# Four transformer blocks on eight cores: the feed-forward is taken one sequence at a time, the modulation is kept as rows and spread by DMA, and clears and turns change places

## The diff under test

- `up`, `gelus` and `down` work on one sequence (128 columns) instead of two (256). In a slot the order is now `up(g, 0)`, `flip_rows(g, 1, 1)`, `down(g, 0)`, `up(g, 1)`, all in the slot of group g itself, with `down(g, 1)` in the next one behind its second scores. `flip_max` of the next group closes the slot. VectorE subtracts the maxima, adds the residual and takes statistics ahead of the second sequence's maxima.
- `gates_of`, and `shifts_of` of layers 1 to 3, are replaced by `rows_of`: the modulation as rows of 4 partitions, in slot 0. `spread_gates` writes rows to DRAM and reads them back on 128 partitions; `spread_mods` reads shifts and scales back as columns. Layer 0 keeps its columns of shifts.
- The clears of `w_ada_rem` go (its tiles have 17 rows), those of `w_h_rem` on GpSimd wait for `h1_ready1`, those of `qk_pad` and `max_pad` go to ScalarE.
- In the last layer's flow the DVE transposes of the values come behind those of queries and keys and behind parts of the other work.
- `keep_at_work` and `hold` add transposes whose result nobody reads: 38 at the start in place of 32, 12 and 6 behind it, and 43 in the last slot.

```diff
 FCM = [128, 128, 128, 128, 64]
-FC_PIECES = ((0, 2), (2, 4), (4, 5))
+FC_PIECES = ((0, 4), (4, 5))
 FP = len(FC_PIECES)
...
         w_o_rem = [sb(f"w_o_rem{l}", [128, DIM]) for l in range(LAYERS)]
         w_f2 = [sb(f"w_f2{l}", [128, FCT, DIM]) for l in range(LAYERS)]
         w_ada = [sb(f"w_ada{l}", [128, 6 * DIM]) for l in range(LAYERS)]
-        w_ada_rem = [sb(f"w_ada_rem{l}", [128, 6 * DIM]) for l in range(LAYERS)]
+        w_ada_rem = [sb(f"w_ada_rem{l}", [REM + 1, 6 * DIM]) for l in range(LAYERS)]
         mod_main = sb("mod_main", [128, LAYERS, 4, SEQS])
...
+        rows_dram = nc.dram_tensor("rows_dram", [LAYERS, SEQS, 6 * DIM], F32, kind="Internal").ap()
+        gates_dram = nc.dram_tensor("gates_dram", [LAYERS, SEQS, 2 * DIM], F32, kind="Internal").ap()
...
         def need_modulation(eng, g, i, b):
             need(eng, ("t1_done", "t2_done")[i], g, b)
-            eng.wait_ge(setup["mods_kept"], 2 * (2 * layer_of(g) + i + 1))
+            eng.wait_ge(setup["mods_kept"], 2 * (i + 1) if layer_of(g) == 0 else 4 + 2 * layer_of(g))
...
                 cols = slice(0, 6 * DIM) if l else (slice(0, 2 * DIM), slice(2 * DIM, 6 * DIM))[part]
                 done = setup["ada_rest" if part else f"ada{l}"]
                 eng.dma_start(w_ada[l][:, cols], t[f"ada{l}"][0:128, cols]).then_inc(done, 16)
-                if l == 0:
-                    eng.wait_ge(setup["ada_rows_clear"], 1)
-                else:
-                    eng.wait_ge(setup["rows_clear"], 2 * l - 1)
-                eng.dma_start(w_ada_rem[l][0:REM + 1, cols], t[f"ada{l}"][128:DIM + 1, cols]).then_inc(done, 16)
+                eng.dma_start(w_ada_rem[l][:, cols], t[f"ada{l}"][128:DIM + 1, cols]).then_inc(done, 16)
...
+            def spread_gates(l):
+
+                eng.wait_ge(setup["rows_kept"], 2 * l + 1)
+                at = mod_rows[:, l, :].rearrange("s (w k n) -> s w k n", w=2, k=3)[:, :, 2, :]
+                eng.dma_start(gates_dram[l].rearrange("s (w n) -> s w n", w=2), at).then_inc(setup[f"gates_out{l}"], 16)
+                eng.wait_ge(setup[f"gates_out{l}"], 16)
+                eng.dma_start(gates[:, l, :, :].rearrange("p s n -> p (s n)"),
+                              gates_dram[l].rearrange("s n -> (s n)").partition_broadcast(128)).then_inc(setup[f"gates_in{l}"], 16)
+
+            def spread_mods(l):
+
+                eng.dma_start(rows_dram[l], mod_rows[:, l, :]).then_inc(setup[f"mods_out{l}"], 16)
+                eng.wait_ge(setup[f"mods_out{l}"], 16)
+                for i in range(2):
+                    for w in range(2):
+                        at = (3 * i + w) * DIM
+                        for to, n0, n1 in ((mod_main, 0, 128), (mod_last, 128, DIM)):
+                            eng.dma_start(to[:, l, 2 * i + w, :], rows_dram[l][:, at + n0:at + n1].rearrange("s n -> n s"),
+                                          allow_slow_non_contiguous=True)\
+                               .then_inc(setup[f"mods_in{l}"], 16)
...
             load_ada(0, 1)
             load_ada(1)
             load_late(0)
+            load_ada(2)
             load_main(0, 1)
-            for l in range(1, LAYERS):
-                if l > 1:
-                    load_ada(l)
-                load_main(l, 0)
-                load_late(l)
-                load_main(l, 1)
+            spread_gates(0)
+            load_ada(3)
+            load_main(1, 0)
+            load_late(1)
+            load_main(1, 1)
+            spread_gates(1)
+            spread_mods(1)
+            load_main(2, 0)
+            load_late(2)
+            load_main(2, 1)
+            spread_gates(2)
+            spread_mods(2)
+            load_main(3, 0)
+            load_late(3)
+            load_main(3, 1)
+            spread_gates(3)
+            spread_mods(3)
...
             def clear_weights():
                 for l in range(1, LAYERS):
-                    eng.memset(w_ada_rem[l][:, :], 0.0).then_inc(setup["rows_clear"], 1)
                     eng.memset(w_h_rem[l][:, :], 0.0).then_inc(setup["rows_clear"], 1)
...
             def clear_rest():
                 eng.memset(oT_rem[:, :], 1.0).then_inc(setup["ones"], 1)
                 eng.memset(gelu[:, FCT - 1, :], 1.0).then_inc(setup["ones"], 1)
+                eng.memset(h2T_rem[:, :], 1.0).then_inc(setup["h2_ones"], 1)
...
             for b in range(GB):
                 rstd_of(0, 0, b)
+            eng.wait_ge(S["h1_ready1"], 2)
             clear_weights()
             clear_rest()
...
+            def clear_pads():
+                eng.wait_ge(setup["tables"], 1)
+                for b in range(GB):
+                    eng.activation(qk_pad[b][:, :, :].rearrange("p s n -> p (s n)"),
+                                   table_use[:, 0:1].broadcast_to([128, 2 * PADDED]), ACT.Copy).then_inc(setup["pads_clear"], 1)
+
+            def clear_maxima():
+                for b in range(GB):
+                    eng.activation(max_pad[b][:, :], table_use[:, 0:1].broadcast_to([128, PADDED]), ACT.Copy)\
+                       .then_inc(setup["maxes"], 1)
...
+            def keep_rows(l, part):
+                eng.wait_ge(setup["rows_done"], max(0, 2 * l - 1) + part + 1)
+                if l:
+                    to, n = mod_rows[:, l, part * 3 * DIM:(part + 1) * 3 * DIM], 3 * DIM
+                    eng.activation(to, bank_of(f"RW{l}{part}")[0:SEQS, 0:n], ACT.Copy).then_inc(setup["rows_kept"], 1)
+                else:
+                    to = mod_rows[:, 0, :].rearrange("s (w k n) -> s w k n", w=2, k=3)[:, :, 2, :]
+                    eng.activation(to, bank_of("RW00")[0:SEQS, 0:2 * DIM].rearrange("s (w n) -> s w n", w=2), ACT.Copy)\
+                       .then_inc(setup["rows_kept"], 1)
...
-                eng.wait_ge(setup["gates_kept"], SEQS)
+                eng.wait_ge(setup["gates_in0"], 16)
...
-            def gelus(g, pieces):
-                if not ok(g):
+                need(eng, "fc2_done", g - 1, b)
                 if g == 0:
                     eng.wait_ge(setup["ones"], 4 * GB + 2)
-                for piece in pieces:
+                for piece in range(FP):
                     t0, t1 = FC_PIECES[piece]
-                    need(eng, "fc1_done", g, piece)
+                    need(eng, "fc1_done", g, b * FP + piece)
                     m = FCM[t0]
-                    eng.activation(gelu[0:m, t0:t1, :].rearrange("p t n -> p (t n)"),
-                                   bank_of(f"F{piece}")[0:m, 0:(t1 - t0) * GT], GELU[layer_of(g)])\
+                    src = bank_of(f"F{b}{piece}")[0:m, 0:(t1 - t0) * TOK].rearrange("p (t n) -> p t n", n=TOK)
+                    eng.activation(gelu[0:m, t0:t1, b * TOK:(b + 1) * TOK], src, GELU[layer_of(g)])\
                        .then_inc(S["gelu_ready"], 1)
             load_x((0,))
             load_gains()
             load_x((1,))
             c_exps()
+            clear_pads()
+            eng.activation(table_use[:, 1:2], table_use[:, 0:1], ACT.Ln, bias=1.0).then_inc(setup["log_table"], 1)
             modulated(0, 0)
...
                 guess_roots(0, b)
-            for s in range(SEQS):
-                keep_gates(0, s)
+            keep_rows(0, 0)
+            clear_maxima()
             for b in range(GB):
...
             for g in range(NG):
                 P, N = g - 1, g + 1
-                gelus(P, (0, 1, 2))
                 if g:
                     first_use("exp_table", g, ACT.Exp)
                 else:
-                    keep_gates(1, 0)
+                    for l in (1, 2):
+                        keep_rows(l, 0)
+                        keep_rows(l, 1)
                 exponentials(g, 0, (0, 1, 2, 3))
-                if g == 0:
...
                     bend_gates()
                 copy_o(g, 1)
                 queries(N, 0)
-                mixed_values(N, 0)
                 copy_oT(g, 1)
                 queries(N, 1)
+                mixed_values(N, 0)
+                modulated(g, 1)
                 mixed_values(N, 1)
-                modulated(g, 1)
-                for l, s in SLOT_GATES.get(g, ()):
-                    keep_gates(l, s)
+                if g == 0:
+                    keep_rows(3, 0)
+                    keep_rows(3, 1)
                 first_use("gelu_table", g, GELU[layer_of(g)])
-            gelus(NG - 1, range(FP))
+                for b in range(GB):
+                    gelus(g, b)
...
-            def clear_pads():
-                for b in range(GB):
-                    eng.memset(qk_pad[b][:, :, :], 0.0).then_inc(setup["pads"], 1)
-                    eng.memset(max_pad[b][:, :], 0.0).then_inc(setup["maxes"], 1)
-                eng.wait_ge(setup["pads"], GB)
+            def mark_key_rows():
+                eng.wait_ge(setup["pads_clear"], GB)
                 for b in range(GB):
                     units = qk_pad[b][:, 1, :].rearrange("p (h r) -> p h r", r=ROWS)
                     eng.memset(units[:, :, MAX_ROW:MAX_ROW + 1], 1.0).then_inc(setup["pads"], 1)
```

(163 more changed lines are left out.)

43 lines of the change are left out of this document (15 added, 28 removed), and 10 rows, old and new, of tables (BANK, b).

## The computation

```python
ada = silu(c) @ w_ada + b_ada
shift_a, scale_a, gate_a, shift_f, scale_f, gate_f = jnp.split(ada, 6, axis=-1)
x = x + gate_a[:, None, :] * _attn(_modulate(_ln(x), shift_a, scale_a), w_qkv, b_qkv, w_proj, b_proj)
h = _modulate(_ln(x), shift_f, scale_f)
h = jax.nn.gelu(h @ w_fc1 + b_fc1, approximate=True) @ w_fc2 + b_fc2
return x + gate_f[:, None, :] * h
# _modulate(x, shift, scale) = x * (1.0 + scale[:, None, :]) + shift[:, None, :]
```

## The kernel as it stood

| | |
|---|---|
| time, median of 3 | 324.2 us |
| the profiled execution | 323.08 us, span of its slowest core 321.5 us |
| spans of the cores | 311.3 to 321.5 us |
| mean granted TensorE clock of the cores | 0.882 to 0.908 |
| PE busy | 253.6 us (79%) |
| DVE, ACT, POOL busy | 160.8, 122.7, 30.3 us |
| the chain that ended last | PE 56%, DVE 19%, issue 13%, ACT 7% |

### One profiled run, no edit

One profiled execution on the slowest core, in us unless ns is written; L12 is line 12 of the kernel. 1 busy time (PEld: TensorE's weight loads), 2 busy tenths in 40 slices (PEclk: granted clock), 3 DMA queues, 4 the chain that ended last, 5 costly groups with the idle time before them and its releaser, 6 DMA issues.

```text
span 321.5 us, 7935 instructions; the slowest of 8 cores (311.3 to 321.5 us)
## 1 busy us (share of the span) xinstructions
PE 253.6 (79%) x2512; PEld 191.3 (59%) x2512; DVE 160.8 (50%) x462; ACT 122.7 (38%) x292; POOL 30.3 (9%) x70
## 2 busy tenths in 40 slices
PE   6297988486998899889979998888569884696556
PEld 6255865365866586668557756675357643584344
DVE  5846662754826472647364526473553535541321
ACT  1014035522463346344734353446123361234221
POOL 5700010022101010101000101010000100000000
PEclk9759779769999999999999869999657897799859
DMA  2676510000000000000000000000000000000000
GB/s 41 197 176 174 151 52 3 0 2 1 3 3 0 2 3 0 2 3 3 0 2 3 2 1 2 0 3 2 0 2 2 2 0 2 0 3 20 1 0 19
DMA packets 7089, 7.10 MB, mean 22 GB/s; under 512 B 1253, under 2 KB 5890, under 8 KB 7050
## 3 DMA queue, kind: packets, MB, share of 16 engines
q1 hardware_dynamic: 5930, 6.31, 7.6%
q10 hardware_dynamic: 1120, 0.30, 0.4%
HBM read 6.31 MB, written 0.29 MB: 21 GB/s over the span
## 4 chain that ended last, share of the span: by engine, by line
PE 56%; DVE 19%; issue 13%; ACT 7%; DVEq 2%; DMA 1%; ACTq 1%; POOLq 0%; POOL 0%; SPq 0%
PE E_bank L1081 7%; PE S_bank L1003 7%; PE E_bank L1082 6%; PE S_bank L1025 5%; PE E_bank L967 4%; PE E_bank L947 4%; PE E_bank L968 4%; PE E_bank L1094 3%; PE E_bank L978 3%; PE E_bank L1040 3%; DVE normed L692 3%; DVE max_pad L775 2%; PE E_bank L1065 2%; DVE x L813 2%; DVE stats L668 2%
## 5 line engine op out<-in xcount | busy, mean ns | idle before, releaser
L775 DVE TENSOR_REDUCE max_pad<-S_bank 128x4 f32<-128x512 f32 x64 | 41.5, 682 | 37.2 <-PE S_bank L1003 37.2
L522 ACT ACTIVATE probs<-S_bank 128x512 f32<-128x512 f32 x64 | 34.5, 597 | 38.2 <-PE S_bank L1025 38.2
L375 POOL TENSOR_TENSOR rstd<-var,neg_half 128x1 f32<-128x1 f32 x32 | 17.5, 548 | 275.7 <-DVE var L682 202.8
L1081 PE MATMUL E_bank<-h2T,w_h 128*128 128x256 f32 (+1 forms) x80 | 28.6, 443 | 9.7 <-DVE h2T L704 9.7
L554 ACT ACTIVATE gelu<-E_bank 128x512 f32<-128x512 f32 (+1 forms) x24 | 12.6, 524 | 50.3 <-PE E_bank L1082 50.3
L810 DVE TENSOR_TENSOR gated<-E_bank,gates 128x144 f32<-128x144 f32 x32 | 9.7, 303 | 41.0 <-PE E_bank L1066 31.7
L1025 PE MATMUL S_bank<-qT,kT 32*128 32x128 f32 x512 | 24.1, 299 | 5.5 <-DVE qT L783 5.4
L1082 PE MATMUL E_bank<-h2T_rem,w_h_rem 128*128 128x256 f32 (+1 forms) x80 | 26.7, 419 | 0.0
L1025 PEld LDWEIGHTS S_bank<-qT,kT 32*128 32x128 f32 x512 | 20.7, 197 | 8.8 <-issue 7.7
L1081 PEld LDWEIGHTS E_bank<-h2T,w_h 128*128 128x128 f32 (+1 forms) x80 | 15.2, 207 | 14.9 <-issue 12.1
L1003 PE MATMUL S_bank<-kT,qT 32*128 32x128 f32 x512 | 22.8, 321 | 0.0
(11 more groups left out here) (123 smaller groups left out, 419.1 us busy)
## 6 DMA issues: line engine op xcount, KB each, us to landing
w_ada<-in_ada SPq DMA_DIRECT2D x3, 432.0 KB
w_f<-in_f_w SPq DMA_DIRECT2D x4, 288.0 KB
w_h<-in_h_w SPq DMA_DIRECT2D x4, 288.0 KB
w_h<-in_h_w SPq DMA_DIRECT2D x4, 216.0 KB
x<-in_x ACTq DMA_DIRECT2D x2, 144.0 KB, 6.6
w_ada<-in_ada SPq DMA_DIRECT2D x1, 288.0 KB
w_o<-in_o_w SPq DMA_DIRECT2D x4, 72.0 KB
out_x<-x SPq DMA_DIRECT2D x4, 72.0 KB, 1.6
```

What stands on the lines that cost most here:

```text
L375: eng.tensor_tensor(rstd[i][:, b:b + 1], var[i][:, b:b + 1], neg_half[:, 0:1], ALU.pow)\
L522: eng.activation(probs[b][:, j, :], S_bank[j][:, :], ACT.Exp, scale=float(HD) ** -0.5)\
L775: eng.tensor_reduce(max_pad[b][:, :].rearrange("p (c r) -> p c r", c=CH)[:, :, j * ROWS + MAX_ROW], S_bank[j][:, :].rearrange("p (c k) -> ...
L1081: eng.matmul(o, w_h[l][:, cols], h2T[:, :], start=True, stop=False)
```

## A guess before measuring

It took the kernel as bound by PE and a chain crossing PE, DVE and ACT in each slot. Opening, slots, last layer and end summed as 324.2 - 10 - 10 - 4 - 4 = 296 us, range 286 to 309.

## Measured

The kernel now needs 5.0% less time.

The changed kernel took 308.6 us (median of 4 runs, 305.25 to 310.44) against 324.25 us of the kernel before. The ratio is 0.950, with a 95% interval of 0.940 to 0.960. In some executions the cores of one die run longer at a lower clock: medians are of all runs, ratios leave such runs out, and where a profile has such a die only the other die is read.

The account below looks back on a forecast made before the run.

Parts of the forecast that it names:

- The opening: Before slot 0: with clears later and gates and shifts off the way, first scores near 22 instead of 32.34 us: -10 us.
- The slots: Seven slots: feed-forward by sequence fills waits and frees the shifted scores from both down-projections; 1.5 us each, -10 us.
- the two closed waits: In each slot: the first feed-forward matmul's 1.22 us for the second sequence's h2T, and another wait after the scores.
- may win back more clock: Whole kernel: PE may run at a higher clock than before; named as a pull on the sum, without a size.
- The narrower matmuls: Matmuls made narrower by the change may pay for their weight loads: a few us more, not in the sum.
- The last layer: Values' turns go off the way of output transposes, which waited 1.76 us and more: 2 us in two slots, -4 us.
- The end: Behind the last slot: feed-forward by sequence and at full clock, where it started at 309.92 at half clock: -4 us.
- The rival, the spread in pieces of four bytes: Layers 1 to 3: over 2,000 pieces a layer; if late for slot 1, engines stand, near 330 us; slower overall 0.05.

## Looking back

### Why the prediction was right about the direction, and where one of its terms failed

The prediction put the time at 296 us, the range at 286 to 309 and the chance of faster at 0.91. The kernel went from 324.25 to 308.56 us, so the direction was right, but the likeliest time lay 12.6 us too low. The range held by 0.4 us, which is luck: two of the four runs lay above it, and a gain of 28 us had been forecast where 15.7 came. Point by point:

**The opening: right in kind, six to eight tenths in size.** It forecast that the normalised tile no longer stalls against GpSimd's clears, that queries, keys and values run at full clock, and that the first scores start 10 us earlier, near 22 us. The stall did go (5.41 us on five of eight cores and 1.62 on the others before, 0.3 on all after), and the first matmul pair went from 1.78 to 0.96 us. The first scores start 7.5 us earlier on the slowest core (32.3 to 24.9) and 6.0 on the mean of the cores (29.5 to 23.5).

On the slowest cores the three parts of this term read as follows. The matmuls of queries, keys and values start 3.4 us earlier where 5.3 was forecast (16.70 to 13.34), as they now waited 1.43 us for the weights' remainder. They take 3.0 in place of 5.9 us, the 3 us forecast. Behind them the way to the first scores went only from 9.8 to 8.6 us. The prediction had read twelve us there, ten of them shifts and gates; the trace of before has 9.8, and 6.9 of them shifts and gates (22.59 to 29.51). And on this core the transposes of queries and keys then ran at half clock.

Up to the first division of attention sums in slot 0 the mean gain is 8.2 us. With the clears put back early the first scores came 1.3 us later, and the kernel took 311.3 in place of 308.6 us, with intervals that touch. Without the added transposes the first scores came 2.0 us later (25.5). With the feed-forward put back for both sequences they came no later, but the first division came 2.7 us later. What is left of the gain is put down to the shifts and gates that went off the way, and no run shows that by itself.

**The slots: the term that failed.** It gave 1.5 us to each of seven slots, 10 us in all, for the two closed waits, with the removed modulation work mostly counted inside. The waits did close, but step 0 (from slot 0 to slot 1) grew from 41.2 to 41.8 us, and the four steps from slot 1 to slot 5 (each from the start of the first sequence's division in one slot to that in the next, mean over the cores) went from 127.0 us in all to 126.8. The missing part is TensorE's clock. Before, the gates' and shifts' matmuls stood in TensorE's waits, and the granted clock there was 1.00, 1.00, 0.98 and 0.95. The change took them out, made a new wait ahead of the shifted scores, and the clock became 0.92, 0.95, 0.91 and 0.90. In the changed kernel one such step took 30.6 us at clock 1.00 and the next 32.3 at 0.89, both on its slowest core:

```profile
116.50:147.10 30.60, 26.84 (x308) 20.58 (x308) 16.30 (x47) 14.60 (x36) 2.19 (x4) 1.00 0.01 2
147.10:179.40 32.30, 29.20 (x308) 22.73 (x308) 16.18 (x45) 14.41 (x35) 2.19 (x4) 0.89 0.01 2
```

(A window each: length, busy us and count of PE, PEld, DVE, ACT, POOL, then the clock, the DMA share and GB/s.) With 14 useless transposes in the new wait the clock was 1.00 in all four steps, they took 30.4 to 30.6 us, 121.8 in all, and the kernel 299.0 us. That is 1.3 us a step less than the kernel before, near the 1.5 forecast: the waits' price was about right at full clock, and the clock, which the sum put at nothing here, took back 5.0 of the 5.2 us (126.8 against 121.8). Some 0.7 us a step of it is the order by sequence, by a comparison at equal clock that is not quite clean (30.4 with 14 transposes a slot, against 31.1 for both sequences at once with 26). The remark that TensorE "may win back more clock" came true at both ends and was the reverse in the middle. VectorE's longer list ahead of the shifted scores does not explain it: with its maxima put first, exponentials came 1.4 us earlier behind the subtraction (5.1 against 6.5), and the kernel took 306.5 us, the same within the interval.

**The narrower matmuls.** It allowed a few us for weight loads. Up-projection pairs went from 0.43 us apart at 256 columns to about 0.22 at 128; the five of one sequence take 2.5 us, the ten of both 5.0, against 4.7 before. That is 0.3 us a slot, as small as it was put.

**The last layer: short, and not by the wait that it named.** Forecast were 4 us for the values' turns, on top of the 1.5 us of each of the two slots, so 7 in all; the steps from slot 5 to slot 7 gave 4.2 us (74.9 to 70.7, at clock 0.81 and 0.87). The wait named, TensorE's for the tile of the output transposes, did not close; the two waits for the values' turns shrank. Slot 6 of the slowest core before:

```profile
265.84 0.63 PE L988 MATMUL E_bank<-ident,vT 128*128 128x128 f32 x4 [1.36 <-DVE vT L765]
267.62 0.63 PE L988 MATMUL E_bank<-ident,vT 128*128 128x128 f32 x4 [0.93 <-DVE vT L765]
270.01 0.45 PE L1055 MATMUL E_bank<-ident,o_tok 128*128 128x128 f32 x1 [1.76 <-DVE o_tok L794]
```

and of the slowest core after:

```profile
255.92 0.45 PE L1111 MATMUL E_bank<-ident,o_tok 128*128 128x128 f32 x1 [2.04 <-DVE o_tok L838]
257.00 1.09 PE L1042 MATMUL E_bank<-ident,vT 128*128 128x128 f32 x4 [0.43 <-DVE vT L809]
261.89 1.09 PE L1042 MATMUL E_bank<-ident,vT 128*128 128x128 f32 x4 [0.40 <-DVE vT L809]
```

These turns now run at half clock (1.09 against 0.63 us). With the 14 transposes a slot the two steps took 66.4 us, 8.5 less than before.

**The end: right in size.** Forecast were 4 us behind the last slot; the last stretch gave 4.5 (24.1 to 19.6, at clock 1.00 in place of 0.79). It takes both the transposes and the order: without the transposes the last stretch took 24.8 us, and with them but with both sequences at once 23.2.

**The rival, the spread in pieces of four bytes, did not come.** Layer 1's eight reads of shifts and scales were issued from 45.8 to 50.5 us and landed in 2 to 3 us each; VectorE used them at 79.7 us.

**The main cause.** The kernel is 15.7 us faster because TensorE's idle stretches were closed or filled in the opening (8.2 us), in the last layer (4.2 us) and at the end (4.5 us), and much of what that gives is clock, not the waits' own length. The middle gave nothing, because the removed modulation work had kept the clock full there. Four runs show it. Without the change's own useless transposes the kernel took 318.0 us, and 3.6 of the 5.0 percent of gain were gone. With the feed-forward put back for both sequences, and all else of the change kept, the whole gain was gone (323.4 us). With that kernel's waits filled by 26 useless transposes in each of six slots, 12.2 us of it returned (311.2 us; by ratios to the kernel before 10.9). And with 14 in each of seven slots of the changed kernel it took 299.0 us. These sums don't add up to 15.7; that each alteration sends TensorE to half clock at another place fits the clocks of the stretches, but was not taken apart further. How much of the 4.2 us of the last layer is the turns' order alone was not run by itself; the kernel with both sequences at once had 4.5 and 3.4 us less in these two steps than the kernel before (on cores 4 to 7, at clock 0.89 and 0.90), so the order by sequence, at its lower clock, gave part of that away. No run put the old modulation work back, so what its removal gave in the opening stays open.

The Trainium skill, page "TensorE: Matmul & The Clock Gate", section "Loop structure matters more than you think", says that whether matmuls stay warm (at the higher clock) is decided by the loop nest. The trace agrees as far as this: the same matmul pair took 0.59 us where TensorE's list filled the stretch ahead of it and 1.06 where it left it idle.

### What to carry to other kernels

Before taking small work off TensorE, look at whether it stands in a wait and what the granted clock is in that stretch: at 1.00 that work may be what holds the clock, and its removal then costs more than it gives (steps of 34 us in place of 31). Price a closed wait at equal clock, and price the clock by itself from two stretches of one kernel that differ in it. Where a wait can't be closed, a dozen transposes of the identity into a free bank are a cheap probe: here 14 in a slot took 8 to 10 us off.

### What the runs showed of the hardware that was not expected

- With the feed-forward back for both sequences TensorE waited 2.0 and then 1.4 us, with two transposes between, and fell to half clock only behind both, in the middle of a run of dense matmuls (0.59 us a pair, then 0.92, then 1.06). With 2 us of transposes in the first of these waits and 1.1 us left of the second, the pairs stayed at 0.59 us.
- A VectorE operation on 144 columns (0.29 us alone) met GpSimd's clears, which began 0.16 us ahead of it: it took 1.6 to 1.7 us on some cores and lasted to the end of all the clears on others (5.41 us against six weight clears and two smaller, 3.38 against three of each). The Trainium skill, page "SBUF — State Buffer", section "Who interferes with whom", says that VectorE's `tensor_scalar` can need a port pair that GpSimd also uses, and that whoever issues first holds it for the whole instruction. The trace agrees in that the clear was first and the tile was held up; that the tile then waited for the second clear as well (1.62 us, to 10.40, where that clear ended at 10.31), and on five cores of eight for the whole row, is what this case adds.
- 512 elements of 4 bytes, read from DRAM as four on each of 128 partitions, landed 2.2 us after their issue (median of 12), and the 576 KB broadcast of the gates in 3.8 us.
